# A 1 KB gap behind every 8 KB weight row in HBM

## The chip, the cores and the metric

The kernel runs on all 8 cores of one Trainium2 chip. Each core works on one batch element and has its own copy of all weights in HBM. The metric is the device time of the slowest core in microseconds, as the median of several runs.

## What is computed

A gated cross-attention layer and a mixture-of-experts layer, twice, on `x` of 128 rows by 256 features per core:

```
x = x + tanh(g_xattn[0]) * attention0(layernorm(x), ctx, mask)
x = x + tanh(g_ffn[0])   * moe0(layernorm(x))   # 8 experts, 1024 hidden, top 2, gelu
x = x + tanh(g_xattn[1]) * attention1(layernorm(x), ctx, ctx)
x = x + tanh(g_ffn[1])   * moe1(layernorm(x))   # 64 experts, 176 hidden, top 6, silu, and a shared expert of 352
```

Every expert is computed for every row and weighted by its routing weight, so that all expert weights are read once: 41 MB a core, in float32.

## The kernel before

The hidden columns of both expert layers are cut into 38 units of 512: units 0 to 15 belong to the first layer (`FIRST1` is 16), units 16 to 37 to the second. A unit v needs an up matrix (256 x 512, `up(v)`, line 297) and a down matrix (512 x 256, `down0` and `down1`, lines 325 to 327 and 336 to 338). Per partition each is 4 KB.

The host packs the up weights of unit v+1 and the down weights of unit v into one "pair" of 8 KB per partition, 1 MB in all. `w_pairs` holds 37 pairs, one behind the other with nothing between: partition p of a pair begins 8 KB behind partition p-1. The up weights of unit 0 (`w_first`, 4 KB per partition) and the down weights of unit 37 (`w_last`) are tensors of their own, as are the shared expert's `w_sh_up` and `w_sh_down`.

SyncE issues nearly all loads, in a fixed order written out by hand: part of the activations, `w_first`, pairs 0 to 15, the shared expert's two tensors, a part of `pack`, pairs 16 to 36, `w_last` (lines 227 to 235). `load_pair(v)` (line 216) waits until the slot in `weights_sb` is free; there are 12 slots (`PAIR_SLOTS`). DMAs on this queue land in the order in which they were issued.

What follows the landing of pair v: ScalarE rounds its down half into `split` (`upper_weights(v)`, line 472), VectorE subtracts for the remainder (`lower_weights(v)`, line 593), and TensorE runs the down product of unit v, as three products per chunk. `up(v+1)` reads the other half of the pair unrounded. In the first layer TensorE's order is up(v), then down0(v-2), and at the end down0(14) and down0(15). ScalarE's order from unit 8 on is gelu(v), then `upper_weights(v+1)`; so `upper_weights(15)` stands between gelu(14) and gelu(15), and VectorE's `lower_weights(15)` ahead of `split_hidden0(15)` (lines 611 and 603), which feeds down0(15). Between the two expert layers lies a chain that nothing else can fill: the last `add_expert`, the norm, the second attention, the shared expert's up products (lines 654, 587, 431 to 441, 311), before `up(16)` starts.

Of the kernel before, what the change touches and what calls it, by code (L numbers as in the profile page):

```python
# [15 lines left out]
B, S, D = 8, 128, 256  # L16
# [14 lines left out]
UP, DOWN = KD * UNIT, CHUNKS * D  # L31
# [3 lines left out]
SH_PAD = SH_CHUNKS * P  # L35
SH_UP, SH_DOWN = KD * 2 * SH_PAD, SH_CHUNKS * D

PAIR_SLOTS, SPLIT_SLOTS, HID_SLOTS = 12, 6, 3


# [44 lines left out]
def ups_through(v):  # L85

    return v + 1 if v < FIRST1 else v + 3


def flamingo_kernel(nc, pack, b2, w_first, w_pairs, w_last, w_sh_up, w_sh_down, out):  # L90
    with ExitStack() as stack:
        def sb(name, shape, dt=F32):
            return stack.enter_context(nc.sbuf_tensor(name, shape, dt))

        def sem(name):
            return stack.enter_context(nc.semaphore(name))
# [65 lines left out]
        weights_sb = sb("weights_sb", [P, PAIR_SLOTS, UP + DOWN])  # L162
# [19 lines left out]
        first_up_in = sem("first_up_in")  # L182
        pair_in = [sem(f"pair_in{s}") for s in range(PAIR_SLOTS)]
# [22 lines left out]
        def up_of(v):  # L206
            return weights_sb[:, (v - 1) % PAIR_SLOTS, 0:UP].rearrange("p (k f) -> p k f", k=KD)

        def down_of(v):
            return weights_sb[:, v % PAIR_SLOTS, UP:UP + DOWN]  # L210
# [3 lines left out]
        @block.sync  # L214
        def _(sp):
            def load_pair(v):

                if v >= PAIR_SLOTS - 1:
                    sp.wait_ge(up_done, ups_through(v - PAIR_SLOTS + 1))
                if v >= PAIR_SLOTS:  # L220
                    sp.wait_ge(w_lo, v - PAIR_SLOTS + 1)
                if v < UNITS - 1:
                    sp.dma_start(weights_sb[:, v % PAIR_SLOTS], w_pairs[v]).then_inc(pair_in[v % PAIR_SLOTS], 16)
                else:
                    sp.dma_start(down_of(v), w_last).then_inc(pair_in[v % PAIR_SLOTS], 16)

            sp.dma_start(packed[:, X_T:CTX_T], pack[:, X_T:CTX_T]).then_inc(first_in, 16)
            sp.dma_start(up_of(0).rearrange("p k f -> p (k f)"), w_first).then_inc(first_up_in, 16)
            for v in range(FIRST1):
                load_pair(v)  # L230
            sp.dma_start(sh_down_sb[:], w_sh_down).then_inc(sh_down_in, 16)
            sp.dma_start(sh_up_sb[:].rearrange("p k f -> p (k f)"), w_sh_up).then_inc(sh_up_in, 16)
            sp.dma_start(packed[:, GATE1:PACK], pack[:, GATE1:PACK]).then_inc(gate1_in, 16)
            for v in range(FIRST1, UNITS):
                load_pair(v)
            sp.wait_ge(x_final, 1)
            sp.dma_start(out, xs).then_inc(stored, 16)
            sp.wait_ge(stored, 16)
# [620 lines left out]
```

## Time and profile before

| | before |
|---|---|
| median of 3 runs | 149.72 us (149.47 to 149.98) |
| the profiled execution | 149.9 us |
| its span on the slowest core (core 1) | 148.0 us |
| spans of the 8 cores | 147.4 to 148.0 us |
| TensorE busy | 142.1 us, 96% |
| VectorE, ScalarE busy | 110.9 us, 92.0 us |
| HBM read | 41.42 MB, 281 GB/s over the span |

The span runs from the first to the last instruction of a core; some 1.9 us of the profiled execution lie outside it. A busy TensorE is not TensorE at its peak, since matmuls overlap and their ends are modelled. The page cuts the span into 40 slices of 3.7 us. Its "DMA" digits are the mean busy share of 16 DMA engines, and "GB/s" is what they moved in the slice.

### The profile page before, as it was taken

The numbers are of one execution on the slowest core, as the hardware profiler recorded it, in microseconds if no ns is written. First come the engines' busy times: TensorE is split into PE (matmuls) and PEld (weight loads), VectorE is DVE, ScalarE is ACT, GpSimd is POOL, SyncE is SP. The second block draws the span as 40 slices with busy tenths as digits, with TensorE's granted clock in tenths as the row PEclk, the third lists the DMA queues.
The fourth block names the chain that finished last, engine by engine and source line by source line (L and its number), as shares of the span: only waits on it lengthen the run. The fifth ranks groups of instructions, "written<-read, shape, count | busy, mean of one in ns | idle before, by whom it ended". The sixth has DMA issues, their size and how long they took to land.

```text
span 148.0 us, 2907 instructions; the slowest of 8 cores (147.4 to 148.0 us)
## 1 busy us (share of the span) xinstructions
PE 142.1 (96%) x1099; PEld 135.2 (91%) x1099; DVE 110.9 (75%) x194; ACT 92.0 (62%) x172; POOL 4.9 (3%) x14
## 2 busy tenths in 40 slices
PE   7989999999999999969999999999999999999992
PEld 7969999989999999857999999999999999999991
DVE  0547999878778788683689987698777776777762
ACT  3157966555768555827669976767766557666330
POOL 2101400000000000000100000000000000000000
PEclk9999999999999999999999999999999999999999
DMA  5999999999999999999999999999999999700001
GB/s 126 224 303 339 317 319 352 339 326 299 352 326 326 339 337 303 353 332 339 310 352 341 319 359 328 345 310 343 339 345 330 330 352 324 261 6 0 0 4 35
DMA packets 6509, 41.74 MB, mean 282 GB/s; under 512 B 728, under 2 KB 1248, under 8 KB 1760
## 3 DMA queue, kind: packets, MB, share of 16 engines
q1 hardware_dynamic: 6336, 41.36, 85.1%
q10 hardware_dynamic: 160, 0.20, 0.4%
q8 instruction: 9, 0.15, 0.4%
q14 instruction: 4, 0.03, 0.1%
HBM read 41.42 MB, written 0.13 MB: 281 GB/s over the span
## 4 chain that ended last, share of the span: by engine, by line
PE 67%; DMA 24%; DVE 4%; issue 2%; ACT 1%; POOL 0%; DVEq 0%; POOLq 0%
PE ps_up L297 33%; DMA weights_sb<-in_w_pairs 24%; PE ps_o L336 14%; PE ps_o L338 7%; PE ps_up L265 3%; PE ps_up L311 2%; PE ps_o L325 2%; PE ps_o L326 1%; PE ps_o L327 1%; PE ps_m L359 1%; ACT split L472 1%; PE ps_up L441 1%; PE ps_a L373 1%; DVE stats L587 1%; PE ps_up L431 0%
## 5 line engine op out<-in xcount | busy, mean ns | idle before, releaser
L297 PE MATMUL ps_up<-xt,weights_sb 128*128 128x128 f32 x592 | 71.9, 275 | 0.0
L297 PEld LDWEIGHTS ps_up<-xt,weights_sb 128*128 128x128 f32 x592 | 69.0, 192 | 0.9
L593 DVE TENSOR_TENSOR split<-weights_sb,split 128x1024 fp32r<-128x1024 f32 x38 | 46.3, 1220 | 5.4 <-ACT split L472 5.4
L472 ACT ACTIVATE split<-weights_sb 128x1024 fp32r<-128x1024 f32 x38 | 40.1, 1059 | 9.0 <-DMA weights_sb<-in_w_pairs 9.0
L336 PE MATMUL ps_o<-split,hid_hi 128*128 128x512 f32 x84 | 31.8, 413 | 0.0
L603 DVE TENSOR_TENSOR hid_lo<-hid,hid_hi 128x512 fp32r<-128x512 f32 (+1 forms) x38 | 26.0, 684 | 1.6 <-ACT hid_hi L482 1.0
L505 ACT ACTIVATE act_sb<-ps_up 128x512 f32<-128x512 f32 x21 | 12.5, 597 | 17.6 <-PE ps_up L297 17.6
L338 PE MATMUL ps_o<-split,hid_lo 128*128 128x256 f32 x84 | 23.4, 279 | 0.0
L664 DVE TENSOR_TENSOR hid<-act_sb,comb_t 128x512 f32<-128x512 f32 x21 | 14.5, 691 | 10.7 <-ACT act_sb L505 10.7
L325 PE MATMUL ps_o<-split,hid_hi 128*128 128x256 f32 x68 | 20.4, 301 | 0.7 <-DVE hid_lo L603 0.7
L494 ACT ACTIVATE hid<-ps_up,packed 128x128 f32<-128x128 f32 x60 | 17.0, 369 | 6.5 <-PE ps_up L297 6.5
L326 PE MATMUL ps_o<-split,hid_hi 128*128 128x256 f32 x68 | 19.2, 282 | 0.0
L327 PE MATMUL ps_o<-split,hid_lo 128*128 128x256 f32 x68 | 19.2, 282 | 0.0
L336 PEld LDWEIGHTS ps_o<-split,hid_hi 128*128 128x128 f32 x84 | 15.8, 189 | 2.8
L338 PEld LDWEIGHTS ps_o<-split,hid_lo 128*128 128x128 f32 x84 | 15.9, 189 | 0.0
L482 ACT ACTIVATE hid_hi<-hid 128x512 fp32r<-128x512 f32 (+1 forms) x22 | 13.6, 619 | 2.9 <-DVE hid L765 1.3
L325 PEld LDWEIGHTS ps_o<-split,hid_hi 128*128 128x128 f32 x68 | 12.9, 190 | 1.4 <-issue 1.2
L326 PEld LDWEIGHTS ps_o<-split,hid_hi 128*128 128x128 f32 x68 | 13.0, 191 | 0.0
L327 PEld LDWEIGHTS ps_o<-split,hid_lo 128*128 128x128 f32 x68 | 12.9, 190 | 0.0
L611 DVE CAST hid_hi<-hid 128x512 fp32r<-128x512 f32 x16 | 6.8, 423 | 2.3 <-ACT hid L494 1.2
L265 PE MATMUL ps_up<-const-float32-0.0 128*128 128x128 f32 x20 | 4.5, 398 | 0.8 <-PEq L851 0.8
L265 PEld LDWEIGHTS ps_up<-const-float32-0.0 128*128 128x128 f32 x20 | 4.2, 302 | 0.8 <-issue 0.7
(146 smaller groups left out, 83.7 us busy)
## 6 DMA issues: line engine op xcount, KB each, us to landing
weights_sb<-in_w_pairs SPq DMA_DIRECT2D x37, 1024.0 KB, 27.6
sh_up_sb<-in_w_sh_up SPq DMA_DIRECT2D x1, 768.0 KB, 31.3
weights_sb<-in_w_first SPq DMA_DIRECT2D x1, 512.0 KB, 5.8
weights_sb<-in_w_last SPq DMA_DIRECT2D x1, 512.0 KB, 24.3
sh_down_sb<-in_w_sh_down SPq DMA_DIRECT2D x1, 384.0 KB, 31.7
packed<-in_pack ACTq DMA_DIRECT2D x1, 190.0 KB, 3.1
packed<-in_pack SPq DMA_DIRECT2D x1, 128.0 KB, 2.8
out_x<-x_rows SPq DMA_DIRECT2D x1, 128.0 KB, 1.8
```

Source lines behind the costliest of these rows:

```text
L297: m = nc.tensor.matmul(dst[:, c * S:(c + 1) * S], up_of(v)[:, k, c * P:(c + 1) * P], (xr_t if v == 0 else xt)[:, k, :], start=k == 0, stop ...
L325: nc.tensor.matmul(dst, hi, weights[:, 0, cols], start=start and c == 0, stop=False)
L326: nc.tensor.matmul(dst, hi, weights[:, 1, cols], start=False, stop=False)
L327: m = nc.tensor.matmul(dst, lo, weights[:, 0, cols], start=False, stop=stop and c == CHUNKS - 1)
L336: nc.tensor.matmul(dst[:].rearrange("p (h d) -> p h d", h=2), hi, weights[:, :, cols], start=start and c == 0, stop=False)
L338: m = nc.tensor.matmul(dst[:, D:2 * D], lo, weights[:, 0, cols], start=False, stop=stop and c == chunks - 1)
L472: nc.scalar.activation(split[:, v % SPLIT_SLOTS, 0, :], down_of(v), ACT.Copy).then_inc(w_hi, 1)
L482: nc.scalar.activation(hid_hi[:, at % HID_SLOTS, 0:chunks, :], hid[:, at % 2, 0:chunks, :], ACT.Copy).then_inc(hid_hi_done, 1)
L494: m = nc.scalar.activation(hid[:, v % 2, c, :], src, ACT.Gelu_apprx_tanh, bias=packed[:, col:col + 1])
L593: nc.vector.tensor_tensor(split[:, slot, 1, :], down_of(v), split[:, slot, 0, :].bitcast(F32), ALU.subtract).then_inc(w_lo, 1)
L603: nc.vector.tensor_tensor(hid_lo[:, slot, 0:chunks, :], hid[:, at % 2, 0:chunks, :], hid_hi[:, slot, 0:chunks, :].bitcast(F32), ALU.subtra ...
L664: nc.vector.tensor_tensor(hid[:, at % 2], act_sb[:, at % 2], comb1_t[:].unsqueeze(1).broadcast_to([P, CHUNKS, S]), ALU.mult).then_inc(scal ...
```

## The change

In HBM each partition's row of a pair is followed by 1 KB of zeros, so that rows begin 9 KB apart, and a pair takes 1.125 MB. The rows of `w_first`, 4 KB long, are set 9 KB apart too (5 KB of zeros behind each). The DMAs read only the 8 KB and 4 KB, so the bytes moved, the number of DMAs, their order and their targets are the same. `w_last`, the shared expert's weights and `pack` are laid out as before. Nothing on TensorE, ScalarE, VectorE or GpSimd changes.

```diff
+ROW_PITCH = UP + DOWN + D
...
                 if v < UNITS - 1:
-                    sp.dma_start(weights_sb[:, v % PAIR_SLOTS], w_pairs[v]).then_inc(pair_in[v % PAIR_SLOTS], 16)
+                    sp.dma_start(weights_sb[:, v % PAIR_SLOTS], w_pairs[v, :, 0:UP + DOWN]).then_inc(pair_in[v % PAIR_SLOTS], 16)
...
-            sp.dma_start(up_of(0).rearrange("p k f -> p (k f)"), w_first).then_inc(first_up_in, 16)
+            sp.dma_start(up_of(0).rearrange("p k f -> p (k f)"), w_first[:, 0:UP]).then_inc(first_up_in, 16)
...
-    shared = {"b2": a["L0_ffn_b2"], "w_first": w_up[0], "w_last": w_down[-1],
-              "w_pairs": np.concatenate([w_up[1:], w_down[:-1]], axis=2), "w_sh_up": w_sh_up, "w_sh_down": w_sh_down}
+    def with_gap(rows):
+
+        gap = np.zeros(rows.shape[:-1] + (ROW_PITCH - rows.shape[-1],), np.float32)
+        return np.concatenate([rows, gap], axis=-1)
+
+    shared = {"b2": a["L0_ffn_b2"], "w_first": with_gap(w_up[0]), "w_last": w_down[-1],
+              "w_pairs": with_gap(np.concatenate([w_up[1:], w_down[:-1]], axis=2)), "w_sh_up": w_sh_up, "w_sh_down": w_sh_down}
```

`UP + DOWN` is 2048 floats (8 KB) and `D` is 256 (1 KB), so `ROW_PITCH` is 9 KB.

## Rows read from the trace of the kernel before

**Rows 1.** The page: head, engines, 40 slices and DMA packets.

```profile
PE 142.1 (96%) x1099; PEld 135.2 (91%) x1099; DVE 110.9 (75%) x194; ACT 92.0 (62%) x172; POOL 4.9 (3%) x14
...
DMA  5999999999999999999999999999999999700001
GB/s 126 224 303 339 317 319 352 339 326 299 352 326 326 339 337 303 353 332 339 310 352 341 319 359 328 345 310 343 339 345 330 330 352 324 261 6 0 0 4 35
DMA packets 6509, 41.74 MB, mean 282 GB/s; under 512 B 728, under 2 KB 1248, under 8 KB 1760
```

**Rows 2.** Waits, whole span: who waited for whom, us, times, longest.

```profile
ACT split L472 <- DMA weights_sb<-in_w_pairs: 9.0, 8, 2.0
```

**Rows 3.** Timeline of ScalarE, first layer: start, us, instruction, idle before and its releaser.

```profile
37.00 1.06 ACT L472 ACTIVATE split<-weights_sb 128x1024 fp32r<-128x1024 f32 x1 [0.83 <-DMA weights_sb<-in_w_pairs]
...
59.78 1.06 ACT L472 ACTIVATE split<-weights_sb 128x1024 fp32r<-128x1024 f32 x1 [1.96 <-DMA weights_sb<-in_w_pairs]
60.74 1.13 ACT L494 ACTIVATE hid<-ps_up,packed 128x128 f32<-128x128 f32 x4
```

**Rows 4.** Timeline of TensorE, end of the first layer.

```profile
57.85 1.95 PE L297 MATMUL ps_up<-xt,weights_sb 128*128 128x128 f32 x16
...
62.39 0.28 PE L327 MATMUL ps_o<-split,hid_lo 128*128 128x256 f32 x1
...
63.38 0.36 PE L325 MATMUL ps_o<-split,hid_hi 128*128 128x256 f32 x1 [0.71 <-DVE hid_lo L603]
```

**Rows 5.** Chain that ended last, end of the first layer: start us, us, what.

```profile
24.47 35.29 DMA weights_sb<-in_w_pairs
```

**Rows 6.** Timeline of VectorE, end of the first layer.

```profile
60.94 1.23 DVE L593 TENSOR_TENSOR split<-weights_sb,split 128x1024 fp32r<-128x1024 f32 x1 [1.44 <-ACT split L472]
...
63.15 0.48 DVE L654 SCALAR_TENSOR_TENSOR x_rows<-ps_o,comb,x_rows 128x256 f32<-128x256 f32 x1
63.66 0.96 DVE L598 TENSOR_TENSOR sh_split<-sh_down_sb,sh_split 128x768 fp32r<-128x768 f32 x1
65.08 0.48 DVE L654 SCALAR_TENSOR_TENSOR x_rows<-ps_o,comb,x_rows 128x256 f32<-128x256 f32 x1 [0.46 <-PE ps_o L327]
```

**Rows 7.** Timelines of core 0: up(15), upper_weights(15), up(16).

```profile
58.46 1.28 PE L297 MATMUL ps_up<-xt,weights_sb 128*128 128x128 f32 x10
...
59.08 1.06 ACT L472 ACTIVATE split<-weights_sb 128x1024 fp32r<-128x1024 f32 x1 [0.72 <-DMA weights_sb<-in_w_pairs]
...
73.44 1.83 PE L297 MATMUL ps_up<-xt,weights_sb 128*128 128x128 f32 x14
```

**Rows 8.** Timeline of core 1, TensorE: up(16), the second layer's start.

```profile
73.76 1.49 PE L297 MATMUL ps_up<-xt,weights_sb 128*128 128x128 f32 x11
```

**Rows 9.** Stretches of core 1: us, TensorE clock, DMA share, GB/s.

```profile
4.00:5.00 1.00, 1.00 1.07 232
5.00:6.00 1.00, 1.00 1.11 180
6.00:7.00 1.00, 1.00 0.56 160
...
8.00:60.00 52.00, 1.00 1.00 328
64.00:124.00 60.00, 1.00 1.00 336
```

**Rows 10.** Stretch 4 to 8 us of core 6, same columns.

```profile
4.00:8.00 4.00, 1.00 0.84 185
```

**Rows 11.** DMA issues: queue, count, KB each, median us to landing.

```profile
weights_sb<-in_w_first SPq DMA_DIRECT2D x1, 512.0 KB, 5.8
```

**Rows 12.** Timeline: issue of w_first, and TensorE's first up product.

```profile
1.17 0.41 SPq L228 DMA_DIRECT2D weights_sb<-in_w_first  x1
...
10.46 1.54 PE L297 MATMUL ps_up<-xr_t,weights_sb 128*128 128x128 f32 x12
```

**Rows 13.** Line 472 from 64 us on: ns min/median/max, first and last start us.

```profile
L472 ACT ACTIVATE split<-weights_sb x22: 1048/1052/1064, 70.3 to 135.2; 128x1024 fp32r<-128x1024 f32 x22
```

## The prediction

> **What bounds the kernel now.** I read the page first. TensorE is busy for 96% of the span and the DMA digits stand at 9 from the second slice to the 34th, while the moved GB/s wander between 224 and 359 [rows 1]. So two resources look full at once, and the question is which of them is late where. The waits answer it: nobody but ScalarE waits for the weight pairs, 8 times, 9.0 us in all, the longest 2.0 us [rows 2]. ScalarE's timeline puts them in time: the first is before the `upper_weights(8)` that starts at 37.00 us, the last before `upper_weights(15)` at 59.78 us [rows 3]. All 22 roundings of the second layer wait for no DMA [rows 13]. So the stream of pairs falls slowly behind in the first layer, and never binds in the second.
>
> Seven of the eight waits cost TensorE little: it runs two units behind on the down products, so that ScalarE's lateness is covered. The eighth is not covered. After up(15), which starts at 57.85 us, TensorE has only down0(13) and down0(14) left, and the last matmul of these starts at 62.39 us; down0(15) starts at 63.38 us, released by VectorE's `hid_lo` [rows 4]. The chain of waits goes from there back to the landing of pair 15: its piece of 35.29 us from 24.47 us ends at 59.76 us [rows 5]. From landing to down0(15) it is 63.38 - 59.76 = 3.6 us: rounding (1.06 us), `lower_weights(15)` (1.23 us, from 60.94 us), the hidden split [rows 3, 6].
>
> The stream itself: from 8 to 60 us core 1 moves 328 GB/s, from 64 to 124 us 336 GB/s, with the 16 engines busy throughout [rows 9]. Ahead of that lies a dip: 232, 180 and 160 GB/s in the three microseconds from 4 to 7 us, in two of them with a busy share over 1 [rows 9]. Core 6 shows it too, with 185 GB/s from 4 to 8 us [rows 10]. This is the time in which `w_first` and the first pair are read.
>
> **The change part by part.** All terms are taken against the profiled execution, 149.9 us with a span of 148.0 us, 0.2 us above the median of 149.72 us; the difference that comes out is then taken off the median.
>
> Instructions: none is added or removed on any engine. Of the packets, 6509 less the 1760 under 8 KB leaves 4749 [rows 1], and 37 pairs of 128 partition rows are 4736 of them. So each partition's 8 KB is a packet of its own already, and the gap splits nothing and adds no packet. SyncE issues the same 37 + 1 DMAs. Cost 0.
>
> The bytes moved are the same. What the change can touch is alone how fast the same packets come out of memory, at the start and in the steady stream. No row shows a 9 KB spacing, so this price is bounded from both sides.
>
> *The dip at the start.* From 4 to 7 us the three stretches moved 232 + 180 + 160 = 572 KB. At the later rate of 328 GB/s they would have moved 984 KB. The shortfall, 412 KB, is 1.26 us of stream. If rows a fixed power of two apart (4 KB and 8 KB) make the engines, all started at the same moment, meet at the same places of memory, a 9 KB spacing gives back up to 1.26 us; if the dip has another cause it gives back nothing. I take half, 0.65 us: the slow packets are the ones of the two tensors that the change respaces, but they are also the first ones of eight cores starting together, and the rows can't part these two.
>
> *The steady stream.* Single slices reach 352 and 359 GB/s, others fall to 299 and 303 [rows 1]. Best and worst slice are +8% and -9% of 330 and bound what the layout could do. But over 52 us and over 60 us the rate is 328 and 336 [rows 9], so slow and fast slices average out to a figure that looks like a limit. I take 0% here, nearest to these long stretches.
>
> *What earlier landings are worth.* Pair 15 was late. Per microsecond by which it lands earlier, down0(15) starts one earlier, until TensorE has no gap left: 63.38 - 62.39 = 0.99 us [rows 4]. Behind that comes VectorE, which must do the add of expert 6 (0.48 us), `lower_shared` (0.96 us) and then the last add at 65.08 us [rows 6]. That add can start once down0(14) is through, at 62.39 + 0.28 = 62.67 us plus some 0.05 us; 62.7 + 0.48 + 0.96 and two gaps of 0.03 us give 64.2 us, against 65.08 - 0.99 = 64.09 us. So of the 0.99 us about 0.9 us is to be had. A second reading, from core 0, agrees: its ScalarE waited 0.72 us, not 1.96 us, for pair 15, and from up(15) to up(16) it took 73.44 - 58.46 = 14.98 us, where core 1 took 73.76 - 57.85 = 15.91 us, 0.93 us more [rows 4, 7, 8]. All that comes before is not helped: the first up product starts at 10.46 us, and `w_first`, issued at 1.17 us, has landed 5.8 us later, at 7.0 us [rows 11, 12]; its being earlier is hidden by 3.5 us of attention. All after up(16) is TensorE's own pace, and an earlier stream buys nothing there [rows 13]. So the gain has a lid of 0.9 us, whatever the memory does.
>
> *What later landings cost.* There is no lid on that side. From 8 to 60 us the stream runs for 52 us, so 1% less rate lands pair 15 by 0.5 us later, and that reaches the end in full, as pair 15 is late already. In the second layer the stream ends near slice 35, at 129.5 us [rows 1], while the last rounding starts at 135.2 us [rows 13], so there 6 us of slack cover the rest.
>
> Sum for the likeliest case: 0 (instructions) - 0.65 us (dip halved, below the lid) + 0 (steady rate) = -0.65 us. 149.72 - 0.65 = 149.07, so 149.1 us.
>
> **The rivals.** (1) *The spacing doesn't matter.* The steady rate hardly differs between 52 and 60 us long stretches of one core, and it may be set by what all cores together ask of memory; the dip then belongs to the common start. For it: the evenness of the long stretches [rows 9]. Against it: the single slices, which go as low as 299 GB/s beside 359 GB/s with the engines just as busy [rows 1]. The time is 149.7 us, with 149.4 to 150.0 us for spread.
>
> The same time comes out if the dip shrinks by less than 0.3 us of stream. The Trainium skill, page "DMA: Bandwidth & Descriptors", section "Latency and other measured facts", speaks for this rival: it lists slow copies for row pitches of 2 MiB and more, nearly the full rate at 512 KiB, and advises either to pad by a few KiB or to lay tiles out contiguously. By it the kernel before, contiguous with 8 KB rows, loses nothing to its pitch, and the sum would be 149.7 us. No row here shows another pitch under the same load.
>
> (2) *The gap makes the stream slower.* Before, a pair is one unbroken megabyte; after, each 8 KB begins at another offset, and every 9th KB is skipped. If memory likes the unbroken order, the steady rate falls. Price: 2% less is 52 x 0.02 = 1.04 us, so 150.8 us; 4% less, about half of the way to the worst slice, is 2.1 us and 151.8 us. It decides as soon as the loss over 52 us exceeds what the dip gives back, that is beyond 1.3% with the dip halved. For it: the rate is high with the unbroken layout as it is. Against it: the packets stay whole, 8 KB each.
>
> (3) *The steady stream gets faster as well*, by 2% or more, or the whole dip goes. Then pair 15 is 1 us earlier or more and the lid holds: 149.72 - 0.9 = 148.8 us. All further speed shows in landings and not in the time.
>
> The Trainium skill, page "HBM Reference", section "Specifications (TRN2)", gives about 358 GB/s as one core's share when both cores of a pair stream. The 336 GB/s of the trace lie 6% under it; by that figure the stream could rise by this much, which is past the lid, and the sum would be rival 3's 148.8 us.
>
> **How the numbers follow.** Forecast (dip partly closed, gain 0.45 to 0.8 us): 0.25. Rival 3 (the lid): 0.17. Rival 1 (no change within 0.45 us): 0.34. Rival 2 (slower by more than that): 0.24. The forecast and rival 3 are one mechanism of two sizes, both a stream that lands earlier, 0.42 together and the likeliest; its own range is 148.7 to 149.3 us, and 149.1 us lies in it. A measurement of this kernel tells about 0.3%, 0.45 us, from no change. So faster 0.42, same 0.34, slower 0.24. The range: below, the lid of 148.8 us with 0.25 us of spread between runs, 148.5 us; above, rival 2 up to 2% of rate, 150.7 us, beyond which I leave 0.14. Within it lies some 0.8.
>
> **What would show each step.** Dip: on core 6 the stretch from 4 to 8 us moves over 240 GB/s instead of 185 [rows 10], and `w_first` lands in under 5.8 us. Steady rate: 8 to 60 us still near 328 GB/s. Pair 15: ScalarE's wait before `upper_weights(15)` shrinks from 1.96 us to about 1.3 us, and TensorE's gap before down0(15) shrinks with it. The lid: with that wait gone, up(15) to up(16) is near 15.0 us on every core. From up(16) to the end it stays 148.0 - 73.8 = 74.2 us. Wrong it would be above all if 8 to 60 us moved less than 324 GB/s: then ScalarE's eight waits grow, TensorE gets gaps ahead of the up products too, and the time rises by half a microsecond for each percent.

## The result and the profile after

The change makes the kernel slower by a little: 150.65 us in the median of 19 runs (149.93 to 151.61), against 149.94 us for the kernel before in 19 runs beside them. The ratio is 1.0045, with a 95% interval of 1.003 to 1.006, some 0.7 us. The forecast was 149.1 us and faster. Ratios leave out executions that were over 1.5% longer than the fastest or had a lowered clock on half of the cores; one chip granted TensorE 0.93 on cores 0 to 3 throughout and gives no ratio.

The profiled execution of after took 149.93 us with a span of 148.0 us on its slowest core, core 6. That is its fastest run of the 19; the other 18 lie between 150.40 and 151.61 us, so the loss has to be read from how its steps moved, not from its end. The page's stream row for that core, and the DMA issue of `w_first`:

```profile
GB/s 112 200 303 308 321 343 334 345 343 325 352 321 336 332 345 320 330 338 341 330 334 352 321 334 332 321 312 348 343 345 323 336 319 343 283 11 0 0 4 35
...
weights_sb<-in_w_first SPq DMA_DIRECT2D x1, 512.0 KB, 7.4
```

`w_first` takes 7.4 us from issue to landing; before it took 6.1 us on the same core and 5.8 us on core 1 [rows 11]. Over the eight cores its landing, counted from the span's start, moved from 7.2 us (mean; 6.6 to 7.8) to 8.0 us (7.0 to 8.6), and pair 1's from 14.0 to 15.0 us. The stretches of core 6 (us, clock, DMA share, GB/s):

```profile
4.00:8.00 4.00, 1.00 0.94 217
8.00:60.00 52.00, 1.00 0.99 331
64.00:124.00 60.00, 1.00 1.00 332
```

From 4 to 8 us the same core moved 185 GB/s before [rows 10], so more now; and yet `w_first` comes later. The rate of a stretch says how many bytes of all transfers came, not whether the one that is waited for is through. The long stretches stand at 331 and 332 GB/s where core 1 had 328 and 336 [rows 9]: the steady stream did not change. Then the timeline of TensorE on core 6, up(1) and up(2), and the waits for pairs over the span:

```profile
12.56 2.03 PE L298 MATMUL ps_up<-xt,weights_sb 128*128 128x128 f32 x16
15.55 2.05 PE L298 MATMUL ps_up<-xt,weights_sb 128*128 128x128 f32 x16 [0.96 <-DMA weights_sb<-in_w_pairs]
```

```profile
ACT split L473 <- DMA weights_sb<-in_w_pairs: 8.6, 9, 1.6
...
PEld ps_up L298 <- DMA weights_sb<-in_w_pairs: 1.2, 1, 1.2
```

ScalarE's waits are much as in [rows 2]. New on this core is a wait of TensorE itself: up(2) starts at 15.55 us, 0.96 us after TensorE was ready, because pair 1 landed at 15.5 us. Before, up(1) and up(2) ran in one piece on the same core, from 12.99 to 16.81 us. This is the mark of the loss. Such a wait was not wholly new, though. After the change six of the eight cores have one, of 0.4 to 1.0 us; before, one core had it, core 0, ahead of up(3):

```profile
18.82 1.35 PE L297 MATMUL ps_up<-xt,weights_sb 128*128 128x128 f32 x10 [0.62 <-DMA weights_sb<-in_w_pairs]
```

The prediction's "nobody but ScalarE waits for the weight pairs" was read on core 1, where it holds.

### The profile page after: what moved, and what is told of

Read it like the earlier page. It is cut to its first block, busy times and chain, and to the rows that moved or that the text cites. A ratio compares the mean times of both kernels' runs of the same rounds, so it can differ in the third digit from the quotient of the medians.

```text
span 148.0 us, 2907 instructions; the slowest of 8 cores (147.1 to 148.0 us)
## 1 busy us (share of the span) xinstructions
PE 142.4 (96%) x1099; PEld 135.3 (91%) x1099; DVE 110.8 (75%) x194; ACT 92.1 (62%) x172; POOL 4.9 (3%) x14
## 4 chain that ended last, share of the span: by engine, by line
PE 86%; DMA 9%; DVE 1%; SPq 1%; issue 0%; ACT 0%; DVEq 0%
PE ps_up L298 44%; PE ps_o L337 14%; DMA weights_sb<-in_w_pairs 9%; PE ps_o L339 7%; PE ps_o L326 6%; PE ps_o L327 5%; PE ps_o L328 5%; PE ps_up L312 2%; PE ps_m L360 1%; PE ps_up L442 1%; PE ps_up L432 0%; PE ps_a L421 0%; PE ps_a L435 0%; DVE x_rows L655 0%; DVE x_rows L800 0%
## 5 line engine op out<-in xcount | busy, mean ns | idle before, releaser
L665 DVE TENSOR_TENSOR hid<-act_sb,comb_t 128x512 f32<-128x512 f32 x21 | 14.5, 691 | 10.8 <-ACT act_sb L506 10.7
```

Of the source, the lines that this page charges most:

```text
L665: nc.vector.tensor_tensor(hid[:, at % 2], act_sb[:, at % 2], comb1_t[:].unsqueeze(1).broadcast_to([P, CHUNKS, S]), ALU.mult).then_inc(scal ...
```

## The experiments

The change, its two parts and the kernel under "Where the pairs begin" first ran on a chip on which the kernel before took 157.09 us. All four took 156.9 to 157.1 us there, so their times tell nothing apart. The change and its parts ran again on another chip.

### The change again, and its parts

The changed kernel beside its parts on one chip, against the kernel before at 150.15 us (35 runs).

> The changed kernel as it is, on this chip beside its parts: 1.0045 of before, and w_first landing on average over the cores some 0.5 to 0.8 us later than before (7.2 us in the trace of before, 8.0 us in that of after).

Measured: 150.59 us, 1.0028 (1.0006 to 1.0051), an interval that holds the expected 1.0045. `w_first` landed at 8.0 us in the mean of the cores.

With only the pairs spaced:

```diff
-            sp.dma_start(up_of(0).rearrange("p k f -> p (k f)"), w_first[:, 0:UP]).then_inc(first_up_in, 16)
+            sp.dma_start(up_of(0).rearrange("p k f -> p (k f)"), w_first).then_inc(first_up_in, 16)
...
-    shared = {"b2": a["L0_ffn_b2"], "w_first": with_gap(w_up[0]), "w_last": w_down[-1],
+    shared = {"b2": a["L0_ffn_b2"], "w_first": w_up[0], "w_last": w_down[-1],
```

> Only the 37 pairs are spaced. Theory S1 (the loss is the respaced w_first, whose landing it delays by 0.5 us and with it all pairs): not slower than before, 0.998 to 1.001, w_first lands near 7.1 us. Theory S2 (the pairs' own spacing): 1.0045.

Measured: 149.99 us, 0.9988 (0.9962 to 1.0014). `w_first` lands at 7.3 us. TensorE waits for a pair on two cores, 0.3 and 0.2 us ahead of up(4). The 37 spaced megabytes cost nothing that can be measured, and bring nothing either.

With only `w_first` spaced, 512 KB of 41 MB:

```diff
-                    sp.dma_start(weights_sb[:, v % PAIR_SLOTS], w_pairs[v, :, 0:UP + DOWN]).then_inc(pair_in[v % PAIR_SLOTS], 16)
+                    sp.dma_start(weights_sb[:, v % PAIR_SLOTS], w_pairs[v]).then_inc(pair_in[v % PAIR_SLOTS], 16)
...
-              "w_pairs": with_gap(np.concatenate([w_up[1:], w_down[:-1]], axis=2)), "w_sh_up": w_sh_up, "w_sh_down": w_sh_down}
+              "w_pairs": np.concatenate([w_up[1:], w_down[:-1]], axis=2), "w_sh_up": w_sh_up, "w_sh_down": w_sh_down}
```

> Only w_first is spaced. S1: 1.0045, some 0.7 us slower, with w_first near 7.7 us, pair 1 near 14.4 us instead of 14.0 us, and up(2) starting later than 14.9 us on the cores where pair 1 is last. S2: 1.000.

Measured: 150.88 us, 1.0053 (1.0025 to 1.0081): the whole loss. `w_first` lands at 8.1 us in the mean, pair 1 at 14.9 us. Core 5 shows the path through the first pairs, core 4, the slowest, the one through pair 15. Timelines of TensorE, up(2) of core 5 first, then up(3) and down0(15) of core 4:

```profile
16.13 2.05 PE L298 MATMUL ps_up<-xt,weights_sb 128*128 128x128 f32 x16 [0.84 <-DMA weights_sb<-in_w_pairs]
...
18.74 2.02 PE L298 MATMUL ps_up<-xt,weights_sb 128*128 128x128 f32 x16 [0.88 <-DMA weights_sb<-in_w_pairs]
...
64.57 0.36 PE L326 MATMUL ps_o<-split,hid_hi 128*128 128x256 f32 x1 [1.25 <-DVE hid_lo L604]
```

Core 5 loses 0.84 us at up(2), and its up(15) starts at 59.01 us where core 1 of the kernel before had 57.85 us [rows 4]; the other 0.3 us are there from its first up product on. Core 4 loses 0.88 us at up(3), and its TensorE then stands for 1.25 us before down0(15), as pair 15 has landed only at 61.0 us. Over all runs of this kernel the spans are 0.3 us longer than before in the mean of the cores and 0.8 us longer on the slowest core: the cores also spread, and the slowest one is the time.

### Where the pairs begin

```diff
-                    sp.dma_start(weights_sb[:, v % PAIR_SLOTS], w_pairs[v]).then_inc(pair_in[v % PAIR_SLOTS], 16)
+                    sp.dma_start(weights_sb[:, v % PAIR_SLOTS], w_pairs[v, 0:P]).then_inc(pair_in[v % PAIR_SLOTS], 16)
...
+    def with_rows(rows):
+
+        return np.concatenate([rows, np.zeros((rows.shape[0], P // 8, rows.shape[2]), np.float32)], axis=1)
```

> Rows unbroken at 8 KB, w_first as before, but 128 KB of zeros behind each pair, so that pairs begin 1.125 MB apart as in the changed kernel. If it is where the pairs begin (theory B), 1.0045; if it is the spacing of the rows inside a pair or w_first, 1.000.

This ran only on the chip where the kernel before took 157.09 us. It took 157.05 us, and as the change itself costs nothing there, its time says nothing. Its landings can be read: `w_first` at 7.1 us, pair 1 at 13.9 us, as before. On the same chip the kernel with only `w_first` spaced has 7.7 and 14.4 us. That pairs begin 1.125 MB apart does not delay the start.

### A later start without any spacing

```diff
+            sp.dma_start(sh_down_sb[:, 0:EARLY], w_sh_down[:, 0:EARLY]).then_inc(sh_down_in, 16)
             sp.dma_start(up_of(0).rearrange("p k f -> p (k f)"), w_first).then_inc(first_up_in, 16)
...
-            sp.dma_start(sh_down_sb[:], w_sh_down).then_inc(sh_down_in, 16)
+            sp.dma_start(sh_down_sb[:, EARLY:], w_sh_down[:, EARLY:]).then_inc(sh_down_in, 16)
```

> All rows as before, but 160 KB of the shared expert's down weights are read ahead of w_first, instead of behind pair 15 (the bytes in all are the same). This starts w_first and the pairs up to 15 later by 160 KB / 328 GB/s = 0.5 us without any spacing. If 0.5 us of later landings is all that respacing w_first does, the time is 1.003 to 1.0045. If the respacing costs in another way, this is 1.000.

Measured: 150.84 us, 1.0052 (1.0022 to 1.0082). `w_first` lands at 8.3 us and pair 1 at 15.0 us, later than the 0.5 us of delay that was meant (on the same chip, with `w_first` unbroken and not delayed, they land at 7.3 and 14.4 us), and close to the landings with `w_first` spaced (8.1 and 14.9 us). So a late start of this size, with all rows laid out as before, costs the same as the change. TensorE of core 4 waits in the same way, here for pair 2 at up(3):

```profile
12.99 3.82 PE L299 MATMUL ps_up<-xt,weights_sb 128*128 128x128 f32 x32
19.62 2.02 PE L299 MATMUL ps_up<-xt,weights_sb 128*128 128x128 f32 x16 [1.17 <-DMA weights_sb<-in_w_pairs]
```

### Which spacing of w_first costs

The kernel with only `w_first` spaced, at four more distances; the edit is one constant:

```diff
-ROW_PITCH = UP + DOWN + D
+ROW_PITCH = UP + D
```

(`UP + D` is 5 KB, `UP + 3 * D` 7 KB, `UP + DOWN` 8 KB, `2 * (UP + DOWN)` 16 KB.)

> Only w_first is spaced, with a gap of 1 KB behind its 4 KB. If any gap costs, w_first lands near 7.9 us and the time is 1.004 to 1.005. If the cost grows with the stretch of memory that the 512 KB are spread over (640 KB here, 1.125 MB in the change), it lies between 1.000 and 1.003.

> Only w_first is spaced, at 7 KB: nearly as far spread as at 8 KB, and not a power of two. Theory A: near 7.2 us, at most 7.6 us, and the time within 0.2% of before. Theory G: 7.7 to 8.1 us, and 1.004 to 1.008.

> Only w_first is spaced, at 8 KB, the same spacing as the pairs' rows have unbroken. If any gap behind w_first's rows costs (the 512 KB are no longer one piece), w_first lands near 7.9 us and the time is 1.004 to 1.005. If it is the 9 KB in particular, 1.000.

> Only w_first is spaced, at 16 KB, so that its 128 rows lie spread over 2 MB. So far w_first landed (mean of the cores) at 7.2 us unbroken, 7.0 us at 5 KB, 8.1 us at 9 KB and 8.4 us at 8 KB. Theory A (rows at equal steps of 8 KB collide, 9 KB a little less): 16 KB is at least as slow as 8 KB, 8.4 us or later, 1.010 or more of before. Theory G (it grows with the stretch of memory, and 8 KB and 9 KB are one level): later still, 9 us or more, in proportion. If any gap above 1 KB costs the same, 8.0 to 8.4 us.

| rows of `w_first` | landing, mean of 8 cores (range), us | pair 1, us | time against before |
|---|---|---|---|
| 4 KB, unbroken | 7.2 (6.6 to 7.8) | 14.0 | 1 |
| 5 KB | 7.0 (6.6 to 7.5) | 13.9 | 1.0021 (1.0000 to 1.0042) |
| 7 KB | 7.7 (7.2 to 8.5) | 14.5 | 1.0050 (1.0026 to 1.0073) |
| 8 KB | 8.4 (8.2 to 8.7) | 15.2 | 1.0108 (1.0083 to 1.0132) |
| 9 KB | 8.1 (6.9 to 8.7) | 14.9 | 1.0053 (1.0025 to 1.0081) |
| 16 KB | 7.6 (6.0 to 9.1) | 14.2 | 1.0102 (1.0073 to 1.0132) |

The rows of the table come from different chips. With `w_first` unbroken, and the pairs unbroken or at 9 KB, `w_first` and pair 1 land at 7.0 and 13.8 us on the chip of 5 and 8 KB, at 7.2 and 14.2 us on that of 7 and 16 KB, and at 7.3 and 14.4 us on that of 9 KB. At 5 KB the landings show no delay, and the interval of the time begins at 1.

Neither theory holds as it was put. It is not the power of two alone, since 7 KB costs 1.0050 where at most 0.2% was expected; it does not simply grow with the stretch of memory, since the mean landing at 16 KB is earlier than at 8 KB. Different spacings do different things to a load. Its semaphore rises in 16 steps (the 16 in `then_inc`), and the trace has the time of each; the load has landed with the last. In the mean of the cores, the first, the middle and the last step of `w_first` come at 5.2, 6.4 and 8.1 us with 9 KB, against 5.7, 6.5 and 7.3 us unbroken on the same chip; with 7 KB at 5.2, 6.5 and 7.7 us, against 5.6, 6.5 and 7.2 us. So at 7 and 9 KB only the last steps are late, and nearly as many bytes come: 211 and 217 GB/s from 4 to 8 us in the mean, against 225 and 222 GB/s unbroken on the same chips. With 8 KB all steps are late, at 7.0, 7.8 and 8.4 us against 5.6, 6.2 and 7.0 us, and 152 GB/s come instead of 234 GB/s.

What 8 KB does is the plainest. The stretch 4 to 8 us of its slowest core, core 3, and then up(2) and up(3) on it:

```profile
4.00:8.00 4.00, 1.00 0.77 145
```

```profile
15.31 2.05 PE L298 MATMUL ps_up<-xt,weights_sb 128*128 128x128 f32 x16 [0.29 <-DMA weights_sb<-in_w_pairs]
20.30 2.02 PE L298 MATMUL ps_up<-xt,weights_sb 128*128 128x128 f32 x16 [1.52 <-DMA weights_sb<-in_w_pairs]
```

142 to 162 GB/s on all eight cores, where the unbroken rows of the kernel before had 185 to 220, and 1.8 us lost by TensorE at up(2) and up(3). What 16 KB does is split the cores. The same stretch for cores 0 to 7, in this order:

```profile
4.00:8.00 4.00, 1.00 0.87 137
4.00:8.00 4.00, 1.00 1.04 287
4.00:8.00 4.00, 1.00 0.98 285
4.00:8.00 4.00, 1.00 0.87 139
4.00:8.00 4.00, 1.00 1.09 315
4.00:8.00 4.00, 1.00 0.99 163
4.00:8.00 4.00, 1.00 0.77 108
4.00:8.00 4.00, 1.00 0.99 272
```

Of each two neighbours (0 and 1, 2 and 3, 4 and 5, 6 and 7) one moves over 270 GB/s and the other under 165. The quick ones have `w_first` at 6.0 to 6.8 us, two of them (6.0 and 6.4 us) earlier than in any other trace, the others at 8.3 to 9.1 us, and the slowest core sets the time: 149.9 us of span on core 0, 146.7 us on core 7. The mean hides this. The Trainium skill, page "HBM Reference", section "Specifications (TRN2)", says that the two cores of a domain share its bandwidth. The pairing in these eight rows agrees with it: together the four pairs of neighbours move 424, 424, 478 and 380 GB/s, where they moved 414, 432, 406 and 399 GB/s before. This is one execution.

### The pairs at 16 KB

The kernel with only the pairs spaced, at 16 KB.

> Only the pairs are spaced, at 16 KB instead of 9 KB; w_first is unbroken. If the stream does not depend on how the rows lie (so far 329 GB/s from 8 to 60 us at 8 KB and at 9 KB), the rate from 8 to 60 us stays within 1% of that of the kernel with w_first alone spaced beside it, and the time at 0.998 to 1.003. If only 9 KB is harmless, the rate falls by 2% or more and the time rises by 1 us or more.

Measured: 150.57 us, 1.0046 (1.0026 to 1.0067), slower, but with neither of the two expected rates. The stretches 8 to 60 us of cores 0, 6 and 7:

```profile
8.00:60.00 52.00, 1.00 0.99 325
8.00:60.00 52.00, 1.00 1.00 322
8.00:60.00 52.00, 1.00 1.00 324
```

The mean of the eight cores is 325.7 GB/s. The kernel with `w_first` at 7 KB, on the same chip and with unbroken pairs, has 330.1 GB/s, from 329 to 332. So 1.3% less of rate, and pair 15 lands at 60.2 us instead of 59.2 us. The chain of core 3:

```profile
24.22 36.90 DMA weights_sb<-in_w_pairs
...
61.13 1.07 ACT split L473
```

The stream is indifferent to 9 KB on the chip where the parts ran (328.9 GB/s with the pairs spaced, 329.0 GB/s with only `w_first` spaced), and not to 16 KB. Each rate is that of one execution, and two executions with unbroken pairs on one chip lay 0.6% apart (333.0 and 334.8 GB/s). On the chip of this run the pairs at 9 KB, with pair 15 in halves, moved 327.8 GB/s. The price agrees with the one that the prediction had set: 1.3% times 0.52 us for each percent is 0.68 us, measured 0.0046 times 149.96 us is 0.69 us. But that is in part luck: the late pair 15 carries only some of it, since TensorE also waits for a pair on six cores, 0.3 to 1.0 us, and up(15) starts 0.3 us later, at 58.6 us in the mean against 58.2 us.

### Pair 15 in two halves

The half of pair 15 that down0(15) needs is read in the old place, its up half behind the shared expert's weights:

```diff
+                if v == FIRST1 - 1:
+                    sp.dma_start(down_of(v), w_pairs[v, :, UP:UP + DOWN]).then_inc(pair_in[v % PAIR_SLOTS], 16)
...
+            sp.dma_start(up_of(FIRST1).rearrange("p k f -> p (k f)"), w_pairs[FIRST1 - 1, :, 0:UP]
+                         ).then_inc(up_split_in, 16)
...
+                elif v == FIRST1:
+                    pe.wait_ge(up_split_in, 16)
```

> The kernel before, but pair 15 is read in two halves: its down half in its old place, its up half (not needed before up(16)) behind the shared expert's weights. This makes the half that down0(15) waits for land 512 KB / 328 GB/s = 1.6 us earlier, with nothing else changed in the order of bytes. If pair 15 sets the end of the first layer, up(15) to up(16) becomes 14.9 to 15.0 us on every core, up(16) lies some 0.5 to 0.9 us earlier on the slowest core, and the time is 0.994 to 0.997. If the wait for pair 15 is not what the end hangs on, 1.000.

Measured: 149.13 us, 0.9994 (0.9980 to 1.0008), nothing. This chip's stream was quicker (333 GB/s from 8 to 60 us in the mean of the cores), and the kernel before took only 149.17 us on it. In the run with `w_first` at 5 KB, on the same chip and with pair 15 whole, the pair lands at 58.1 us and up(15) to up(16) takes 15.0 us on all cores: the gap ahead of down0(15) was not there to be taken away.

> The same, on the changed kernel. Two paths lead from later landings to the end: pair 15, which is taken away here, and the first pairs (pair 1 for up(2), pair 2 and 3 for the next), which shift up(15). In the profiles up(15) starts at 58.4 us on the mean core with w_first spaced, against 58.1 us. So if both paths carry the loss, this stays 0.2 to 0.5 us above the run with the halves alone, at 0.995 to 1.000 of before. If only pair 15 carries it, it is equal to the run with the halves alone; if only the first pairs do, it keeps the whole 0.7 us of distance.

Measured: 150.17 us, 1.0044 (1.0023 to 1.0065). With pair 15 out of the way on all cores, the change keeps its whole 0.7 us, so here the first pairs alone carry it. In the mean of the cores the spans of these runs are 0.3 us longer than before. Its slowest core, core 4, has `w_first` at 8.7 us and waits at up(2) and again at up(4):

```profile
15.50 2.05 PE L304 MATMUL ps_up<-xt,weights_sb 128*128 128x128 f32 x16 [0.38 <-DMA weights_sb<-in_w_pairs]
...
22.58 1.69 PE L304 MATMUL ps_up<-xt,weights_sb 128*128 128x128 f32 x13 [0.28 <-DMA weights_sb<-in_w_pairs]
```

The same halves on another chip, with the pairs at 9 KB and `w_first` unbroken:

> The pairs at 9 KB, w_first unbroken, and pair 15 read as two halves, its down half in the old place. The candidate for the fastest. Where the stream is as slow as in the trace of before (pair 15 lands at 59.4 us), the wait for pair 15 goes, and the time is 0.994 to 0.998. Where the stream is faster (pair 15 at 58 us, as in the run with w_first at 5 KB), there is nothing to take away, and it is 0.999 to 1.001.

Measured: 149.55 us beside 149.96 us, 0.9975 (0.9959 to 0.9991), the only version that is faster than the kernel before beyond its interval. The down half lands at 58.0 us in the mean, and up(15) to up(16) is 15.0 to 15.2 us on all cores. On the slowest, core 5, ScalarE no longer waits for pair 15:

```profile
56.69 1.06 ACT L479 ACTIVATE split<-weights_sb 128x1024 fp32r<-128x1024 f32 x1 [0.80 <-DMA weights_sb<-in_w_pairs]
...
58.71 1.06 ACT L479 ACTIVATE split<-weights_sb 128x1024 fp32r<-128x1024 f32 x1
```

The halves on the layout of before were not tried on this chip; as the pairs alone at 9 KB measured 0.9988 with 1 inside the interval, the gain is most likely that of the halves, but this is argued.

## Why the prediction was wrong

**The dip at the start** is the step that failed. It gave 0.65 us of stream back for the 9 KB spacing, half of 1.26 us. Instead `w_first` landed 0.8 us later with the change, and pair 1 by 1.0 us; spacing `w_first` alone costs the whole loss of some 0.7 us. The step bounded the price below by "nothing", on the thought that the layout before was the colliding one. Unbroken rows of 4 KB and rows 5 KB apart are the quick ones here, rows 7 to 16 KB apart the slow ones. The start could lose, and the range of the step did not have that side. What it asked for did not come either: core 6 moved 217 GB/s from 4 to 8 us, not over 240, and `w_first` landed after 7.4 us, not under 5.8 us. Rival 2 had a loss, but put it in the pairs' unbroken megabyte, and those cost nothing at 9 KB (0.9988). It asked for a rate under 324 GB/s from 8 to 60 us, and the rate was 329 to 332. So it is luck that 150.65 us lies inside the stated range, near its upper end of 150.7 us: that end stood for 2% less rate, and the loss came from the start.

**"All that comes before is not helped"** was read one way only. The 3.5 us by which `w_first` is early are real, and no run shows TensorE waiting for `w_first`. But the pairs stand behind it in the same queue, and they had no such cover: pair 1 landed at 14.0 us and up(2) wanted it at 14.9 us, with up(3) and up(4) behind in the same way. The smallest slack is that of pair 3, which lands 0.5 us ahead of up(4) in the mean of the cores of before; pair 1 has 0.8 us. It was in the trace and was not looked for, as no wait showed on core 1. On core 0 one did, the 0.62 us above. With it, the price of a later start is direct: the run with a later start and no spacing measured 1.0052.

**The steady stream at 0%** was right for 9 KB. The half microsecond for each percent is the size that the pairs at 16 KB measured, though not by pair 15 alone. From up(16) to the end all cores took 74.1 to 74.4 us, before and after, as the prediction had it.

**The lid of 0.9 us** was mis-sized. Taking away the wait for pair 15 brought 0.4 us (149.55 against 149.96 us) on one chip and nothing on another. The working used core 1 of one execution, whose wait of 1.96 us was the longest of the eight cores; what counts is the slowest core of each run, and once pair 15 is early that is whichever core started late. The trace of before shows it too. Core 7 began its first up product at 11.25 us, and its up(15) and up(16) are

```profile
58.64 1.06 PE L297 MATMUL ps_up<-xt,weights_sb 128*128 128x128 f32 x8
...
73.62 1.05 PE L297 MATMUL ps_up<-xt,weights_sb 128*128 128x128 f32 x7
```

14.98 us apart, with no gap left to close, and 0.14 us ahead of core 1's up(16) at 73.76 us [rows 8]. So in that execution an earlier pair 15 was worth some 0.2 us, as the span of core 7 is 147.8 us beside 148.0 us. Core 0, the prediction's second reading, had its shorter wait in part because its up(15) was 0.6 us late by the wait at up(3). The one-for-one rule from landing to down0(15) fits what was measured: no core with pair 15 early needed more than 15.2 us from up(15) to up(16).

**Rivals 1 and 3.** No change (rival 1) holds for the pairs alone. The lid (rival 3) was never reached, as nothing became quicker.

The rule of the Trainium skill that stood by rival 1 (page "DMA: Bandwidth & Descriptors", section "Latency and other measured facts") would have the layout before lose nothing. The runs agree: neither the pairs at 9 KB nor `w_first` at 5 KB beat it. The nearly full rate that it lists at 512 KiB, for copies between HBM tensors, does not carry over to this start: 8 KB between the rows of one 512 KB transfer cost 1.2 us of landing.

Not settled is why rows of 7 to 16 KB apart come later at the start. At 8 KB fewer bytes come (152 GB/s from 4 to 8 us in the mean), at 7 and 9 KB nearly as many come but the last steps of a load are late, and at 16 KB one of two neighbours gets the bytes. How addresses fall on the memory was only argued and not measured. Spacing `w_first` also makes its tensor larger, and may move the tensors behind it in HBM; no run has a larger `w_first` with unbroken rows, so that rival stands. Nor is it shown why the spaced `w_first` suffers and the equally spaced pairs do not; the eight cores starting at one moment is a guess.

## What to carry to other kernels

A queue of loads has a slack for each of its entries, and the smallest one counts: list landing against first use for the first entries too, on every core and even where no wait shows, before calling a delay at the head hidden. Do not space rows in memory on the strength of one dip in the rate; unbroken was as quick as anything tried here, and a 1 KB gap was the only one behind the rows of `w_first` that did not delay the start. Where 8 cores run, look at each core's first landings: a layout can move the mean by 0.4 us only and still push one of two neighbours back by up to 1.9 us (16 KB), and the slowest core is the time.

## What the runs showed that was not expected

- The spacing of 512 KB of 41 MB moves the kernel by up to 1.1% (8 KB), while 9 KB between the rows of the other 37 MB move it by nothing.
- At 16 KB one of each two neighbouring cores reads at 272 to 315 GB/s and the other at 108 to 163 GB/s from 4 to 8 us.
- Chips differ: the same kernel before took 149.17 us on one and 150.15 us on another, and a wait that sets the end on the one is not there on the other.
- On the chip where the kernel before took 157.09 us, all four layouts took 156.9 to 157.1 us. In the changed kernel's trace ScalarE waits for no pair there on cores 0 to 3, the slowest ones: the loads are early, and what they cost can't be seen.
- At 7 and 9 KB the first and middle steps of `w_first` come as early as unbroken ones, and only the last ones are late; at 8 KB all of them are.
